# State-space inputs computed by token, a gap of two turns instead of three, and seven more y additions on VectorE

## What was changed

- The projection exchanges its operands: a tile of normalized tokens is the stationary side and the 48 columns of the tap weights stream, so the result lies by token, 128 partitions by 4 tiles by 48. Its weights lose the gaps of 32 columns, and the biases become rows on all partitions.
- Softplus, exponent, decay and input factor work on 128 x 64 elements by token. The quadratic (`series`) moves from ScalarE to four operations on GpSimd. TensorE transposes each of the four tiles back to rows by state; ScalarE copies the decays out, and the scan reads its inputs from PSUM.
- The step between softplus and scan goes, so every scan comes one turn earlier, and `GAP` is 2.
- ScalarE loads its table for silu by hand in the turn of the softplus.
- `VECTOR_ADDS` goes from 6 to 13: for these tiles VectorE adds y to the residual, and TensorE's product with the scaled identity and ScalarE's eviction are left out.
- Of the products with zeros, those at tiles 20 to 24 and 25, 26 go, those at 35 move to 34, and 14 are added ahead of the y of turn 14.

```diff
-    GAP = 3
+    GAP = 2
-    B_STEP = [step + 1 for step in SOFT_STEP]
-    SCAN_STEP = [step + 1 for step in B_STEP]
+    SCAN_STEP = [step + 1 for step in SOFT_STEP]
...
-    VECTOR_ADDS = 6
+    VECTOR_ADDS = 13
-    PARTS_IDLE = {3: 10, 5: 5, 6: 7, 17: 10, 25: 8, 26: 3, 35: 8}
-    GATE_IDLE = {1: 18, 2: 7, 3: 6, 20: 16, 21: 5, 22: 5, 23: 6, 24: 4}
+    Y_IDLE = {14: 14}
+    PARTS_IDLE = {3: 10, 5: 5, 6: 7, 17: 10, 34: 8}
+    GATE_IDLE = {1: 18, 2: 7, 3: 6}
...
+        def state_space_series(k):
+            if k in SOFT_STEP:
...
+                nc.gpsimd.tensor_tensor(series[:], soft[:], over_tiles(square_scale), ALU.mult).then_inc(series_step, 1)
...
+                nc.gpsimd.tensor_tensor(series[:], series[:], over_tiles(square_bias), ALU.add).then_inc(series_step, 1)
...
+                nc.gpsimd.tensor_tensor(series[:], series[:], series[:], ALU.mult).then_inc(series_step, 1)
...
+                nc.gpsimd.tensor_tensor(series[:], series[:], over_tiles(flat_rest), ALU.add).then_inc(series_ready, 1)
...
+                idle_products(nc, zeros, idle_ps, Y_IDLE.get(h, 0))
...
-                    wait_some(pe, gated_ready, u - 1)
-
-                cols = P - 1 if last_of_seq else P
-                out = s_ps_two[u % 2]
+                    wait_some(pe, logs_in, u)
+
+                out = token_ps[:, i % per_half]
                 for j, (tap, c) in enumerate((tap, c) for tap in range(TAPS) for c in range(DC)):
-                    last = nc.tensor.matmul(out[:, at:at + cols], ssm.w_tap[:, c, tap],
-                                            s_normT[:, s, c, first + tap:first + tap + cols],
+                    last = nc.tensor.matmul(out, s_normT[:, s, c, first + tap:first + tap + P], ssm.w_tap[:, c, tap],
                                             start=j == 0, stop=j == TAPS * DC - 1)
...
+        def state_space_by_state(k):
+            if k in SCAN_STEP:
+                u = SCAN_STEP.index(k)
+                pe.wait_ge(token_ready, u + 1)
+                wait_some(pe, gated_ready, u)
+                for t in range(per_half):
+                    last = nc.tensor.transpose(by_state_ps[:, t * P:(t + 1) * P], by_token[:, t, 0:TURNED_ROWS], ident[:])
+                last.then_inc(by_state_done, 1)
...
-                act.wait_ge(evacuated, u + 1)
-                nc.scalar.activation(soft, soft, ACT.Exp, scale=-1.0).then_inc(exp_ready, 1)
+                act.wait_ge(logs_in, u + 1)
+                nc.scalar.activation(logs[:], logs[:], ACT.Exp).then_inc(exp_ready, 1)
                 act.wait_ge(exp_ready, u + 1)
-                nc.scalar.activation(soft, soft, ACT.Ln, bias=1.0).then_inc(log_ready, 1)
+                nc.scalar.activation(logs[:], logs[:], ACT.Ln, bias=1.0).then_inc(log_ready, 1)
+
+        def state_space_by_state(k):
+            if k in SCAN_STEP:
+                u = SCAN_STEP.index(k)
+                act.wait_ge(by_state_done, u + 1)
+                wait_some(act, gated_ready, u)
+                nc.scalar.activation(decays, by_state_ps[DECAY_ROWS], ACT.Identity).then_inc(decays_ready, 1)
...
-                nc.scalar.activation(decay, soft, ACT.Exp, scale=a_neg[:], bias=decay_bias[:]).then_inc(decay_ready, 1)
...
+                act.wait_ge(exponent_ready, u + 1)
+                nc.scalar.activation(token_delta, exponent[:], ACT.Exp).then_inc(decay_ready, 1)
...
-                nc.scalar.activation(taylor, soft, ACT.Square, scale=square_scale[:], bias=square_bias[:]).then_inc(taylor_ready, 1)
+                nc.scalar.preload_act_table_set("silu_and_others")
...
+        def softplus_inputs(k):
+            if k in LOG_STEP:
...
+                last = nc.vector.tensor_tensor(token_kinds[:, 0:whole_tiles],
+                                               source[:, 0:whole_tiles].rearrange("p t (k n) -> p t k n", n=N),
...
+                nc.vector.scalar_tensor_tensor(logs[:], token_delta, -1.0, token_delta, ALU.mult, ALU.min).then_inc(logs_in, 1)
+
+        def exponents(k):
             if k in SOFT_STEP:
                 u = SOFT_STEP.index(k)
+                dve.wait_ge(log_ready, u + 1)
...
+                nc.vector.scalar_tensor_tensor(soft[:], token_delta, 0.0, logs[:], ALU.max, ALU.add).then_inc(soft_ready, 1)
+                dve.wait_ge(soft_ready, u + 1)
+                nc.vector.tensor_tensor(exponent[:], soft[:], over_tiles(a_neg), ALU.mult).then_inc(exponent_ready, 1)
+
+        def inputs_by_token(k):
+            if k in SOFT_STEP:
...
                 dve.wait_ge(decay_ready, u + 1)
...
+                nc.vector.scalar_tensor_tensor(factor[:], token_delta, 1.0, over_tiles(a_inv), ALU.subtract, ALU.mult).then_inc(scan_step, 1)
...
+                nc.vector.tensor_tensor(factor[:], factor[:], series[:], ALU.add).then_inc(scan_step, 1)
+                dve.wait_ge(scan_step, done + 3)
+                nc.vector.tensor_tensor(token_b, factor[:], token_b, ALU.mult).then_inc(token_ready, 1)
...
+                nc.vector.tensor_tensor_scan(state[:, u % 2], decays, by_state_ps[B_ROWS], before,
+                                             ALU.mult, ALU.add).then_inc(scan_step, 1)
...
-                nc.vector.scalar_tensor_tensor(gated[0:N], s_ps_two[u % 2][C_ROWS], ssm.b_mean[:, 2:3], state[:, u % 2],
-                                               ALU.add, ALU.mult).then_inc(gated_ready, 1)
+                nc.vector.tensor_tensor(gated[0:N], by_state_ps[C_ROWS], state[:, u % 2], ALU.mult).then_inc(gated_ready, 1)
```

More of the change, by code:

```diff
@@ L992, in __init__ @@
         self.E = (Win.shape[1] - self.N) // 2 // self.N
-        self.rows = (self.KINDS - 1) * QUADRANT + self.N
+        self.rows = self.KINDS * self.N
         assert self.E == 2
@@ L997, in __init__ @@
         self.tap, self.conv_b = sb("tap", [P, self.DC, self.taps]), sb("conv_b", [P, self.DC])
-        self.conv_b_neg = sb("conv_b_neg", [P, self.DC])
-        self.b_pair, self.b_mean = sb("b_pair", [self.N, self.KINDS, self.E]), sb("b_mean", [self.N, self.KINDS])
-        self.a_log = sb("a_log", [self.N, 1])
+        self.b_rows, self.b_mean = sb("b_rows", [P, Win.shape[1]]), sb("b_mean", [P, self.rows])
+        self.a_log = sb("a_log", [P, self.N])
         self.w_out = sb("w_out", [self.N + 1, D])
-        self.loads = 6 + self.DC + self.E
+        self.loads = 6 + self.DC
     def load(self, sp, loaded, conv_w, conv_b, Win, b_in, Wout, b_out, A_log):
-        N, E = self.N, self.E
+        N = self.N
         sp.dma_start(self.w_in[:], Win.rearrange("(c p) n -> p c n", p=P)).then_inc(loaded, 16)
@@ L1010, in load @@
             sp.dma_start(self.conv_b[:, c:c + 1], conv_b[c * P:(c + 1) * P].rearrange("(p o) -> p o", o=1)).then_inc(loaded, 16)
[L1012 to L1015, removed]
+        sp.dma_start(self.b_rows[:], b_in.partition_broadcast(P)).then_inc(loaded, 16)
+        sp.dma_start(self.a_log[:], A_log.partition_broadcast(P)).then_inc(loaded, 16)
         sp.dma_start(self.w_out[0:N], Wout).then_inc(loaded, 16)
@@ L1050, in feed_forwards_and_state_space @@
     FLAT = 1e-4
-    DELTA, B_ROWS, C_ROWS = (slice(kind * QUADRANT, kind * QUADRANT + N) for kind in range(3))
+    KINDS = ssm.KINDS
+    DELTA, B_IN, C = range(KINDS)
+    DECAY_ROWS, B_ROWS, C_ROWS = (slice(kind * QUADRANT, kind * QUADRANT + N) for kind in range(KINDS))
+    TURNED_ROWS = (KINDS - 1) * QUADRANT + N
     PROJECT_BEHIND = Y_BEHIND + 2
@@ L1098, in feed_forwards_and_state_space @@
     s_normT = sb("s_normT", [P, sequences, DC, LEFT + seq + RIGHT])
-    soft, decay, taylor, b_bar = (before.quantizer.w[0:N, i * HALF:(i + 1) * HALF] for i in range(4))
+    by_token = sb("by_token", [P, per_half, KINDS * QUADRANT])
+    token_kinds = by_token[:].rearrange("p t (k s) -> p t k s", k=KINDS)[:, :, :, 0:N]
+    token_delta, token_b, token_c = (token_kinds[:, :, kind, :] for kind in range(KINDS))
+    decays = before.quantizer.w[0:N, 0:HALF]
+    logs, soft, exponent, series, factor = (sb(w, [P, per_half, N]) for w in ("logs", "soft", "exponent", "series", "factor"))
+    token_bias, conv_bias, not_last = sb("token_bias", [P, 2, rows]), sb("conv_bias", [P, rows]), sb("not_last", [P, 1])
     state = before.quantizer.w[0:N, 4 * HALF:6 * HALF].rearrange("n (h l) -> n h l", h=2)
     gated = sb("gated", [N + 1, HALF])
-    a, flat, a_neg, a_inv, a_flat, not_flat = (sb(w, [N, 1]) for w in ("a", "flat", "a_neg", "a_inv", "a_flat", "not_flat"))
-    square_scale, square_bias, flat_rest = sb("square_scale", [N, 1]), sb("square_bias", [N, 1]), sb("flat_rest", [N, 1])
-    b_neg, decay_bias = sb("b_neg", [N, 1]), sb("decay_bias", [N, 1])
+    a, flat, a_neg, a_inv, a_flat, not_flat = (sb(w, [P, N]) for w in ("a", "flat", "a_neg", "a_inv", "a_flat", "not_flat"))
+    square_scale, square_bias, flat_rest = sb("square_scale", [P, N]), sb("square_bias", [P, N]), sb("flat_rest", [P, N])
     ident_y = before.quantizer.t[:, 0, 0:P]
     idle_ps = banks[3 * QUADRANT:, 3, 0:2 * P]
```

(44 more changed lines are left out.)

92 lines of the change are left out of this document (36 added, 56 removed).

## The computation

```python
def selective_ssm(x, conv_w, conv_b, Win, b_in, Wout, b_out, A_log):   # N = 16 states, 4 taps
    xc = depthwise_conv(x, conv_w, pad=1) + conv_b       # one token short, then padded with a zero token
    proj = xc @ Win + b_in                                # 16 + 32 + 32 columns
    delta = proj[..., :n]
    B_in = proj[..., n:n + inner].reshape(bsz, seq_len, n, -1).mean(axis=-1)
    C = proj[..., n + inner:].reshape(bsz, seq_len, n, -1).mean(axis=-1)
    A = -exp(A_log)
    dA = softplus(delta) * A
    A_bar = exp(dA)
    taylor = 1.0 + dA / 2.0 + dA * dA / 6.0
    B_bar = where(abs(A) < eps, taylor, (A_bar - 1.0) / A_safe) * B_in
    h = scan(h[t] = A_bar[t] * h[t - 1] + B_bar[t])
    return C * h @ Wout + b_out

def ffn(x, w_gate, w_up, w_down):                         # 256 -> 704 -> 256
    h = silu(fp4_linear(x, w_gate)) * fp4_linear(x, w_up)
    return fp4_linear(h, w_down)                          # both operands in FP4, blocks of 16
```

## Where the time went without the edit

| | |
|---|---|
| three timed runs | 413.6, 415.21, 415.25 us; median 415.21 |
| the profiled execution | 416.21 us, of which the span of its slowest core is 414.4 us |
| spans of the eight cores | 406.3 to 414.4 us |
| busy in the span | TensorE 380.8 us (92%), VectorE 344.0 (83%), ScalarE 246.6 (59%), GpSimd 198.8 (48%) |
| TensorE granted clock, first eight of forty slices | 0.9, 0.9, 0.7, 0.8, 0.7, 0.6, 0.8, 0.8 |
| the same, last twenty slices | 0.9 or more, each |
| products with zeros (L308) | 229, 33.7 us |
| state-space projection (L1462) | 256 matmul records, 30.6 us |
| chain of waits that ended last, by engine | PE 4%, DVE 3%, issue 1%, POOL 1%, DMA 1% |

### One profiled run, no edit

One profiled execution on the slowest core, in us unless ns is written; L12 is line 12 of the kernel. 1 busy time (PEld: TensorE's weight loads), 2 busy tenths in 40 slices (PEclk: granted clock), 3 DMA queues, 4 the chain that ended last, 5 costly groups with the idle time before them and its releaser, 6 DMA issues. The chain is left out here.

```text
span 414.4 us, 9196 instructions; the slowest of 8 cores (406.3 to 414.4 us)
## 1 busy us (share of the span) xinstructions
PE 380.8 (92%) x3314; PEld 268.1 (65%) x3314; DVE 344.0 (83%) x676; ACT 246.6 (59%) x587; POOL 198.8 (48%) x308
## 2 busy tenths in 40 slices
PE   6788798997887899999999999989999899999996
PEld 5354565755666466677777777867766556666675
DVE  1689779889867998998888968984798999999992
ACT  3513524454268766576679647868759666765453
POOL 3530435324426666476456532474534455755440
PEclk9978768888888888899999999999999999999999
DMA  7760000000000006122122421130013232424311
GB/s 202 151 196 0 2 2 3 2 2 2 2 2 0 2 3 75 38 53 63 40 41 59 58 40 38 40 78 1 2 40 40 72 71 65 101 65 90 71 46 51
DMA packets 51791, 19.74 MB, mean 48 GB/s; under 512 B 47761, under 2 KB 50594, under 8 KB 51746
## 3 DMA queue, kind: packets, MB, share of 16 engines
q1 hardware_dynamic: 51458, 18.96, 21.6%
q10 hardware_dynamic: 288, 0.20, 0.2%
HBM read 5.64 MB, written 2.10 MB: 19 GB/s over the span
## 5 line engine op out<-in xcount | busy, mean ns | idle before, releaser
L1282 POOL TENSOR_TENSOR f_t<-f_t,f_inverse 128x256 f32<-128x256 f32 (+1 forms) x64 | 69.4, 1100 | 57.0 <-DVE f_inverse L1793 57.0
L1335 PE MATMUL banks<-gateT,f_xT 128*128 128x192 f16 (+1 forms) x384 | 67.3, 322 | 2.5 <-ACT f_xT L1496 1.6
L1335 PE MATMUL banks<-upT,f_xT 128*128 128x512 f16 (+1 forms) x384 | 64.8, 321 | 0.0
L1335 PEld LDWEIGHTS banks<-gateT,f_xT 128*128 128x128 f16 x384 | 33.8, 99 | 32.0 <-ACT f_xT L1496 11.0
L1742 DVE SCALAR_TENSOR_TENSOR f_total<-f_magic,f_t 128x960 f32<-128x960 f32 (+2 forms) x38 | 39.2, 1032 | 16.9 <-ACT f_magic L1504 16.2
L1335 PEld LDWEIGHTS banks<-upT,f_xT 128*128 128x128 f16 x384 | 35.1, 100 | 16.0 <-issue 3.7
L1717 DVE TENSOR_REDUCE f_scale<-f_t 128x60 f32<-128x960 f32 (+2 forms) x38 | 37.7, 993 | 5.2 <-ACT f_t L1541 2.6
L1529 ACT ACTIVATE f_silu<-banks,units 128x704 f32<-128x704 f32 x32 | 27.1, 847 | 23.7 <-PE banks L1335 23.0
L1496 ACT ACTIVATE f_xT<-banks 128x512 f16<-128x512 f16 x32 | 18.9, 592 | 36.8 <-PE banks L1329 36.7
L1756 DVE SCALAR_TENSOR_TENSOR f_on_grid<-f_magic,f_total 128x960 f16<-128x960 f32 (+2 forms) x38 | 38.8, 1021 | 0.6
L1504 ACT ACTIVATE f_magic<-f_t 128x256 f32<-128x256 f32 (+1 forms) x64 | 35.5, 594 | 4.7 <-POOL f_t L1282 2.9
(11 more groups left out here) (201 smaller groups left out, 828.6 us busy)
## 6 DMA issues: line engine op xcount, KB each, us to landing
out<-x_res SPq DMA_DIRECT2D x8, 256.0 KB, 2.4
x_res<-L_attn_a_x SPq DMA_DIRECT2D x3, 512.0 KB, 18.0
w_rows<-ffn_rows SPq DMA_DIRECT2D x1, 768.0 KB, 11.6
w_rows<-ffn_rows SPq DMA_DIRECT2D x1, 704.0 KB, 19.4
w_rows<-ffn_rows SPq DMA_DIRECT2D x1, 640.0 KB, 15.9
first_weights_sb<-first_weights SPq DMA_DIRECT2D x1, 578.0 KB, 7.9
x_res<-L_attn_a_x SPq DMA_DIRECT2D x2, 256.0 KB, 2.8
f_hT<-f_parts SPq DMA_TRANSPOSE x30, 2.8
```

The source lines that it names most:

```text
L1282: nc.gpsimd.tensor_tensor(t, t, broadcast(inverse[:, blocks].unsqueeze(2), [P, blocks.stop - blocks.start, QBLOCK]), ALU.mult).then_inc(t_ ...
L1335: last = nc.tensor.matmul(out[:, first:end], xT[:, n % 2, c], w[:, side, wc, first:end], start=j == 0, stop=j == len(passes) - 1)
```

## Forecast, written ahead of the run

TensorE was taken to bound the full turns but not the gap. Terms 3.5 + 5 - 2.5 + 4.5 gave 10.5 us, less 1.5 us for new stops: 406.2 us expected, between 400 and 413.

## Timing with the edit

Run time went down by 1.5%.

The changed kernel took 409.06 us (median of six runs, 407.72 to 410.47) against 414.95 us for the kernel before on the same chip. The ratio is 0.9852, 95% interval 0.9821 to 0.9883: 5.9 us or 1.5% faster. The forecast was 406.2 us. The profiled execution took 409.73 us, and the cores' spans are 402.8 to 407.9 us.

The account below looks back on a forecast made before the run.

Parts of the forecast that it names:

- TensorE sets the pace of the full turns: 188 to 258 us, first feed-forward beside state-space projections: TensorE busy 38.7 of 39.0 us, eight turns of about 8.75 us.
- Seven y additions leave TensorE, 3.5 us: Full turns: fp32 products of 0.6 us each, 4.2 us, leave TensorE; VectorE adds at 0.48 us each; 3.5 us counted.
- The projection gets shorter with 48 streamed columns instead of 128, 5 us: State-space projection: loads of 128 columns set its pace, 1.6 us a tile instead of 1.9, 5 us over 16 tiles.
- The transposes give back 2.5 us: State space on TensorE: sixteen new fp32 transposes, in four groups of four, lose an estimated 2.5 us.
- One gap turn fewer, 4.5 us: Around the gap: two half-filled turns, about 6.3 and 7 us, become one full turn of 8.75, saving 4.5 us.
- The dropped zeros cost little, as they mostly filled waits: Around the gap: products with zeros mostly filled TensorE's waits, so dropping them costs little; no size given.
- 1.5 us for new stops: State-space chain hopping VectorE, ScalarE, GpSimd and TensorE within two turns: new stops take 1.5 us off the gain.

## Looking back

### Why the prediction was right, and where it was not

The change made the kernel 5.9 us faster (ratio 0.9852, 0.9821 to 0.9883); 8.8 us were forecast. The main causes are the gap between the two feed-forwards, two empty turns instead of three, and the seven y additions that left TensorE. With the gap of three turns put back alone, the kernel lost 7.3 us and all of the gain; with the seven additions put back alone it lost 6.1 us and all of the gain. The two do not add: with the new state space by token, either one undone also lowers the granted clock, on four or on all eight cores. TensorE's mean clock from 250 to 300 us was 1.00 on all eight cores of the changed kernel, 0.93 to 0.97 on all eight with three turns, and 0.93 on four with the additions undone. The kernel before, without both and without the state space by token, had 1.00 there on seven of eight. The state space by token, with its earlier scan, cost 4.1 us when it stood alone (ratio 1.0098).

Times "from tile to tile" below are between ScalarE's copies of xT for the 32 tiles that pass the two feed-forwards, medians of eight cores. Tiles 8 to 15 are full turns; the step from 15 to 16 holds the gap.

- **TensorE sets the pace of the full turns.** Right. It was busy for 38.7 of 39.0 us before and 38.9 after, and these turns went from 8.4 us or a little more to 7.9.
- **Seven y additions leave TensorE, 3.5 us.** Right in size at full clock: putting them back lengthened tiles 8 to 15, which hold six of the seven, by 2.6 us, 0.4 us a turn, and the step with the gap by 1.0 us. Most of this 1.0 us is a wait of TensorE for ScalarE's eviction of y (1.58 us, against 0.61 us for a DMA), which the forecast did not have. Nor did it have the clock: four cores took 3.3 us more there at a clock of 0.88.
- **The projection gets shorter with 48 streamed columns instead of 128, 5 us.** This step failed and is the largest single miss. It took 30.1 us instead of 30.6. That loads would set the pace was foreseen; what they cost was not. The fp32 weight loads grew from 80 to 128 columns and run beside the products, and the pace was 118 ns a record; with 128 columns streamed behind the same loads it was 122 ns, and before, with 128 columns behind loads of 80, 119 ns. The Trainium skill, "TensorE: Matmul & The Clock Gate", section "LDWEIGHTS (loading the stationary operand)", has the load's time go by its columns and divides them by 1.2 to get nanoseconds: an estimate of 107 ns for 128 columns. The 118 ns measured from record to record are 10% above it. The Trainium skill, in the section "Weight-path perf modes — Fast Weight Load (FWL) and DoubleRow" of the same page, keeps the fast load from fp32. The trace agrees, with 192 ns for the mean fp32 load of 128 columns and 98 to 102 ns for fp16.
- **The transposes give back 2.5 us.** Too much for TensorE: a group of four is busy for 0.60 us, at most 2.4 us for four groups, and 0.43 us pass to the next product, 1.7 us in all.
- **One gap turn fewer, 4.5 us.** The size came out (tiles 15 to 24: 90.8 to 86.3 us), the parts did not. The forecast had two turns of 6.3 and 7 us become one of 8.75. The step with the gap went from four turns of 7.0 us in the mean to three of 7.8 (28.0 and 23.5 us). TensorE's work of one turn moved into fewer, fuller ones, and the state space's new chain runs there; which of the two made them longer was not separated. The clock was missing in the forecast: with three turns put back, a turn of the gap ran at a granted clock of 0.72, which mixes the two levels of 1.2 and 2.4 GHz. TensorE was idle for 0.9 of its 6.1 us. But the kernel before left it idle for 1.3 of 6.3 us in that turn at 1.00, so the waits alone do not explain the fall.
- **The dropped zeros cost little, as they mostly filled waits.** Right for the kernel before: its sixteen zeros in front of one tile's gate products ended at 288.35 us, and the operand was ready at 288.95. The schedule of the changed kernel has other waits: put back there (and 14 others taken out), they lengthened tiles 15 to 24 by 2.7 us on the best core and 4.3 us in the median. The same sixteen then delayed their tile by 1.8 us. The forecast did not see that keeping them would have cost this.
- **1.5 us for new stops.** Right in kind, too small. In the scan's turn ScalarE stands 2.06 us for the transposes, and the second pass of the rounding begins 5.0 us after the start of the projection (261.47 and 256.50 us). In the kernel before it began 2.5 us after it (258.16 and 255.71 us). That is 2.5 us more in this one turn, as a delay of the rounding and not yet of the kernel. With the state space by token alone, tiles 15 to 24 took 2.9 us longer than before, a part of it at a lower clock.

With the projection's 5 us put at the 0.5 measured and the transposes at 1.7, the forecast's own sum gives 5.3 us, close to the 5.9 measured. This is in part luck: a sum takes its terms to be independent, and here either of two parts undone loses the whole gain, while the stops were put too small and the clock had no term.

From the first tile to the last the medians show 7.8 us saved, the measured time 5.9. Where the other 1.9 us are stays open. In the profiled execution two of eight cores lost 3 us to a lower clock in full turns, but a core that did not lose them ended only 0.4 us ahead of the slowest. The way from the start to the first tile is 0.8 us longer in the two profiles, with cores 5 us or more apart in each, so nothing is concluded from it.

Open stay three things. What makes the granted clock fall on some cores and not on others of one program. How the 7.3 us of the third turn split into the turn and the clock: more zeros did not hold the clock. And that the shorter gap needs the state space by token is argued and not tried: the scan a turn earlier has the first pair of results ready in turn 15, in which the sums of the second feed-forward's first tile begin when the gap is two.

### What to carry to other kernels

When the operands of an fp32 product change places, price the weight load by its columns as well as the stream, and take the larger: here loads of 80 columns with 128 streamed and loads of 128 with 48 streamed cost the same. Read the granted clock core by core after a change: TensorE's idle time did not tell where it would fall here, and four cores of one program lost 3.3 us that the other four did not. Products with zeros that fill a wait are free only for the schedule they were placed in: compare their end with the time when the next operand is ready, and place them again, or drop them, whenever the waits move.

### What the runs showed of the hardware

- fp32 products cost 118 ns a record with 48 streamed columns and 122 ns with 128, behind loads of 128 columns, and 119 ns with 128 streamed behind loads of 80 (30.1, 31.2 and 30.6 busy us for 256 records).
- The granted clock fell in turns in which TensorE was still busy for 5.2 of 6.1 us, and in full turns with no wait at all on two cores (0.84 over two turns of 10.6 and 10.5 us). The same program kept 1.00 there on its other cores. Another program kept 1.00 on seven of eight cores with TensorE busy for only 5.1 of 6.3 us in the same turn of the gap.
- Four operations of GpSimd on 128 x 64 fp32 elements, one behind the other, took 0.36, 0.85, 1.02 and 0.32 us by the profile of one core, while VectorE worked beside them, and 0.36, 0.32, 0.29 and 0.98 us on a core of another run.
